# Distances kept in memory by column block, and the first steps of the main loop reordered

## The edit

Distances are stored by column block, so that each batch row's lines of one block lie together; all 16 tiles are stored, and sixteen transfers (four blocks by four quarters of the lines) bring them back once all are stored, half of them issued by SyncE and half by ScalarE. The scan waits by quarter. Weight pieces start two chunks of work later and seven instead of nine go beside the scan; the output weight's scaling moves from ScalarE's end of the block to the start of the main part. In front of the main loop group 0's B and C, their score and the projections of steps 0 and 1 come ahead of its step sizes.

```diff
@@ buffers in memory
-    dist = nc.dram_tensor("distances", (NB, T, S), F32, kind="Internal").ap()
+    dist = nc.dram_tensor("distances", (BLOCKS, NB, T, BI), F32, kind="Internal").ap()
...
-    dist_rows = dist.rearrange("b j i -> (b j) i")
+    dist_rows = dist.rearrange("g b j i -> (b j) g i")
@@ the programme of weight pieces inside the scan
+            FIRST, AHEAD = 2, CHUNKS // 2 - 2
+
+            def in_programme(k):
+
+                return 2 * FIRST <= k < 2 * (FIRST + AHEAD)
...
-            def copy_rows(engine, n, blocks):
+            quarter = T // 4
+
+            def reload(engine, q, blocks):

                 for g in blocks:
-                    for b in range(PAIR):
-                        row = 32 * QUAD[g] + n * PAIR + b
-                        engine.dma_start(Dk[row:row + 1, CHUNK * g:CHUNK * g + T, :],
-                                         ds[T * b:T * b + T, n % 2, BI * g:BI * g + BI]).then_inc(dist_in[g], 16)
+                    first = CHUNK * g + quarter * q
+                    engine.dma_start(Dk[32 * QUAD[g]:32 * QUAD[g] + 32, first:first + quarter, :],
+                                     dist[g, :, quarter * q:quarter * q + quarter, :]).then_inc(dist_in[q], 16)
...
-            groups = ((0, 5), (5, 10), (10, NT - 2))
-            straight = NT - groups[-1][1]
@@ SyncE
                         sp.wait_ge(a_root, n + 1)
-                        sp.dma_start(dist_rows[n * P:n * P + P, :], ds[:, n % 2, :]).then_inc(dist_out[n % 2], 16)
-
-                    def reload(first, end):
-
-                        for par in range(2):
-                            sp.wait_ge(dist_out[par], 16 * len(range(par, end, 2)))
-                        for g in range(BLOCKS):
-                            sp.dma_start(Dk[32 * QUAD[g] + PAIR * first:32 * QUAD[g] + PAIR * end, CHUNK * g:CHUNK * g + T, :],
-                                         dist[PAIR * first:PAIR * end, :, BI * g:BI * g + BI]).then_inc(dist_in[g], 16)
+                        sp.dma_start(dist_rows[n * P:n * P + P], ds[:, n % 2, :].rearrange("p (g i) -> p g i", g=BLOCKS)
+                                     ).then_inc(dist_out[n % 2], 16)
...
-                        if n < NT - straight:
-                            store(n)
-                        else:
-                            sp.wait_ge(a_root, n + 1)
-                            copy_rows(sp, n, range(BLOCKS) if n < NT - 1 else range(2))
-                        for first, end in groups:
-                            if n == end + (0 if end == NT - straight else 1):
-                                reload(first, end)
+                        store(n)
+                    for par in range(2):
+                        sp.wait_ge(dist_out[par], 16 * NT // 2)
+                    for q in range(4):
+                        reload(sp, q, range(2))
...
-                    sp.wait_ge(a_root, NT)
...
-                        if c // 2 >= 1:
-                            store_piece(c // 2 - 1)
+                        if c // 2 >= FIRST:
+                            store_piece(c // 2 - FIRST)
                     look_ups(CHUNKS - 1, 1)
-                    store_piece(E)
-                    sp.wait_ge(up_out[0], 16 * (E + 1))
-                    for k in range(CR):
-                        sp.dma_start(cr[:, k], ctx_tiles[:, PAIR * k:PAIR * k + PAIR]).then_inc(ctx_in[k], 16)
-                    for i in range(E + 1, PIECES):
+                    assert CHUNKS // 2 - FIRST == AHEAD
+                    for i in range(AHEAD, PIECES):
                         store_piece(i)
+                        if i == E + 2:
+                            sp.wait_ge(up_out[0], 16 * (E + 1))
+                        if i >= E + 2 and (i - E) % 3 == 2 and i < E + 2 + 3 * CR:
+                            k = (i - E - 2) // 3
+                            sp.dma_start(cr[:, k], ctx_tiles[:, PAIR * k:PAIR * k + PAIR]).then_inc(ctx_in[k], 16)
@@ VectorE, the scan
-                        if r == 0 and k < BLOCKS:
-                            v.wait_ge(dist_in[k], 16 * (len(groups) + straight * PAIR))
+                        if s % quarter == 0 and s < T:
+                            v.wait_ge(dist_in[s // quarter], 16 * BLOCKS)
@@ ScalarE, the scan and the end of the block
-                    act.wait_ge(a_root, NT)
-                    copy_rows(act, NT - 1, range(2, BLOCKS))
+                    for par in range(2):
+                        act.wait_ge(dist_out[par], 16 * NT // 2)
+                    for q in range(4):
+                        reload(act, q, range(2, BLOCKS))
...
-                        if k // 2 <= E:
-                            (upper_half, lower_half)[k % 2](k // 2)
+                        if in_programme(k):
+                            (upper_half, lower_half)[k % 2](k // 2 - FIRST)
                     carry(CHUNKS - 2)
-                    upper_half(E + 1)
-                    for i in range(E + 1, PIECES):
+                    upper_half(AHEAD)
+                    for i in range(AHEAD, PIECES):
...
-                    act.wait_ge(w_turned, 2)
-                    for c in range(CT):
-                        act.activation(w_out[:, c, :], w_out[:, c, :], ACT.Copy, scale=nw[:, c:c + 1])
@@ TensorE, the scan
                             differences(k - 1)
+                        if in_programme(k):
+                            (raw_part, upper_part)[k % 2](k // 2 - FIRST)
+                        if k >= 1:
                             combine(k - 1)
-                        if k // 2 <= E:
-                            (raw_part, upper_part)[k % 2](k // 2)
-                    raw_part(E + 1)
-                    for i in range(E + 1, PIECES):
+                    raw_part(AHEAD)
+                    for i in range(AHEAD, PIECES):
@@ TensorE, in front of the main loop
                 warm(p_o1, 8)
+                bc_project(0, p_s)
                 dt_logits(0, p_t)
-                bc_project(0, p_s)
+                project(0)
+                score(0, p_s)
+                project(1)

                 for i in range(LAST):
-                    project(i)
+                    if i >= 2:
+                        project(i)
                     segments(i)
@@ ScalarE, in front of the main loop (dt_parts is split into dt_power and dt_logarithm)
                 act.activation(spare[:, :], eps1[:, :], ACT.Sqrt)
+                for c in range(CT):
+                    act.activation(w_out[:, c, :], w_out[:, c, :], ACT.Copy, scale=nw[:, c:c + 1])
                 root_1(slice(0, GT), 1)
...
-                dt_parts(0)
                 bc_take(0, p_s)
+                bc_tanh(0)
+                dt_power(0)
+                take_x(0)
+                tanh_z(0)
+                dt_logarithm(0)
+                tanh_x(0)
+                take_x(1)
+                tanh_z(1)
@@ VectorE, in front of the main loop
                 add_expanded(1)
+                ln_stats(1, "ln1").then_inc(sm["ln1_var"], 1)
+                bc_conv(0, p_s)
                 dt_begin(0, p_t)
-                ln_stats(1, "ln1").then_inc(sm["ln1_var"], 1)
+                bc_make(0)
+                conv(0)
+                make_g(0, p_s)
+                silu_z(0)
                 for _ in dt_finish(0):
                     pass
-                bc_conv(0, p_s)
-
-                for i in range(LAST + 2):
+                silu_x(0)
+
+                for i in range(1, LAST + 2):
```

More of the change, by code:

```diff
@@ L817, in _ @@
                     turned = bank[3][:, :].rearrange("p (r c) -> p r c", c=32)
-                    act.activation(nw[:, :], turned[:, TAPS + 1, 0:CT], ACT.Copy).then_inc(w_turned, 1)
+                    act.activation(nw[:, :], turned[:, TAPS + 1, 0:CT], ACT.Copy)
                     act.activation(cw[:, :, :], turned[:, 0:TAPS, 0:CT].rearrange("p k c -> p c k"), ACT.Copy, scale=0.5)
@@ L1186, in bc_project @@
                     o = 2 * INNER
+                    pe.wait_ge(sm["ln1_xt_v"], 2 * g + 2)
                     up, low_ = upper_rows(g), lower_rows(g)
@@ L1239, in bank_free @@
                     if i < 0:
+                        pe.wait_ge(sm["g_ready"], 1)
                         return
-                    if i == 0:
-                        pe.wait_ge(sm["g_ready"], 1)
                     if g == 0 and c in LATE:
@@ L1271, in segments @@
                         pe.wait_ge(sm["e_done"], i)
-                    else:
-                        pe.wait_ge(sm["bc_conv"], 1)
                     bank_free(i - 1)
@@ L1296, in between @@
                         [TURN_AT] if g == 3 else []) + (list(LATE) if g == 0 else [])
-                    if i == 0 or c in used:
+                    if c in used:
                         pe.wait_ge(sm["e_done"], i + 1)
-                    if i == 0:
-                        score(0, p_s)
                     if g == 0 and c in LATE:
@@ L1500, in ln_rows, with dt_power, dt_logarithm @@
                     ins.then_inc(sm[name + "_rows"], 1)
```

(22 more changed lines are left out.)

## The program it belongs to

```python
def _pairwise_euclidean(a, b):
    aa = jnp.sum(a * a, axis=-1)[:, None]
    bb = jnp.sum(b * b, axis=-1)[None, :]
    ab = a @ b.T
    return jnp.sqrt(jnp.maximum(aa + bb - 2.0 * ab, 0.0))
...
    def row_step(prev_row, d_row):
        first = d_row[0] + prev_row[0]
        def col_step(left, inp):
            d_ij, up, diag = inp
            r = d_ij + jnp.minimum(jnp.minimum(up, left), diag)
            return (r, r)
...
    conv = conv + conv_b[None, :, None]
    xBC_c = jnp.swapaxes(silu(conv), 1, 2)
...
    dt = jax.nn.softplus(dt_proj + dt_bias)
    h = dA[:, :, None, None] * h + dt_t[:, :, None, None] * x_t[..., None] * B_t[:, None, None, :]
    y_t = jnp.einsum('bhds,bs->bhd', h, C_t) + D_param[None, :, None] * x_t
```

## Where the time went without the edit

| | |
|---|---|
| median of 3 runs | 874.19 us (873.47 to 875.95) |
| the profiled execution: its time / its span | 872.41 us / 870.6 us |
| busy TensorE / VectorE / ScalarE / GpSimd | 739.9 / 644.0 / 440.5 / 442.1 us |
| mean granted TensorE clock | 0.943 |
| DMA | 66.53 MB in 67,082 packets |
| distance loop, up to the last clamp's end | 0 to 67.4 us |
| first slot of the scan | 98.29 us |
| first instruction of the main part's block | about 222.9 us |

### One profiled run, no edit

The page is one execution under the profiler, slowest core; times in us unless marked ns, Lnnn a source line. Parts: engine busy times, 40 slices in busy tenths (PEclk is TensorE's granted clock), DMA queues, the critical chain, the costliest instruction groups (busy, mean ns, idle before and its releaser), DMA issues.

```text
span 870.6 us, 16171 instructions
## 1 busy us (share of the span) xinstructions
PE 739.9 (85%) x5740; PEld 583.8 (67%) x5740; DVE 644.0 (74%) x1346; ACT 440.5 (51%) x881; POOL 442.1 (51%) x379
## 2 busy tenths in 40 slices
PE   6860087757768998999999999989889999999998
PEld 4650055524546786678877788778668878878987
DVE  6740278879668889998799989798998797444342
ACT  4850078847435544356454555743446445555533
POOL 6000000000135676679867898677678968443443
PEclk9986599988979999999999999999999999999999
DMA  7777604456601411111111111111022121000000
GB/s 253 176 177 227 145 15 139 137 178 198 218 12 38 134 38 36 51 37 39 36 38 37 38 50 38 28 35 38 25 85 87 37 86 49 1 25 2 25 26 25
DMA packets 67082, 66.53 MB, mean 76 GB/s; under 512 B 13158, under 2 KB 56235, under 8 KB 66748
## 3 DMA queue, kind: packets, MB, share of 16 engines
q1 hardware_dynamic: 66396, 61.09, 24.6%
q10 hardware_dynamic: 608, 4.42, 1.5%
HBM read 51.15 MB, written 12.85 MB: 74 GB/s over the span
## 4 chain that ended last, share of the span: by engine, by line
PE 46%; DVE 18%; issue 6%; POOL 2%; ACT 2%; POOLq 0%; DVEq 0%; ACTq 0%
PE bank L1344 9%; PE bank L1133 7%; PE bank L1134 6%; PE bank L1135 6%; DVE d_acc L1937 4%; PE bank L1332 3%; PE bank L1276 3%; PE bank L1288 2%; DVE d_xc L1954 2%; DVE d_y L1974 2%; PE bank L1405 1%; PE bank L1406 1%; PE bank L1407 1%; DVE d_zs L1947 1%; PE bank L1154 1%
## 5 line engine op out<-in xcount | busy, mean ns | idle before, releaser
L1937 DVE SCALAR_TENSOR_TENSOR d_acc<-bank,cw,d_acc 128x504 f32<-128x504 f32 (+2 forms) x192 | 140.7, 733 | 40.7 <-ACT d_acc L1549 35.6
L1709 POOL TENSOR_TENSOR d_steps<-d_da_s,tri 128x1024 fp32r<-128x1024 f32 x64 | 125.0, 1954 | 24.3 <-DVE d_da_s L1899 24.3
L1344 PE MATMUL bank<-w_out,d_yg 128*128 128x256 f32 x512 | 128.2, 393 | 0.0
L1730 POOL TENSOR_TENSOR d_yg<-d_y,d_zs 128x512 f32<-128x512 f32 x64 | 84.1, 1314 | 85.1 <-DVE d_y L1974 85.0
L1696 POOL MEMSET d_gate<- 128x4 f32 x1 | 0.1, 109 | 205.2 <-POOLq L337 205.2
L1721 POOL TENSOR_TENSOR d_M<-d_decay,d_G 128x512 f32<-128x512 f32 x64 | 87.3, 1364 | 33.2 <-PE bank L1332 19.0
L1344 PEld LDWEIGHTS bank<-w_out,d_yg 128*128 128x128 f32 x512 | 92.5, 190 | 14.4
L1549 ACT ACTIVATE d_acc<-bank,cb,cw 128x512 f32<-128x512 f32 x64 | 49.7, 777 | 82.5 <-PE bank L1135 82.4
L1750 POOL TENSOR_TENSOR d_steps<-d_th,d_steps 128x256 fp32r<-128x256 f32 x72 | 53.0, 757 | 72.2 <-ACT d_steps L1645 70.2
L1740 POOL TENSOR_TENSOR d_accq<-d_accq,d_ysq 128x512 f32<-128x512 f32 x60 | 79.2, 1321 | 0.1
L1133 PE MATMUL bank<-XA,w_in 128*128 128x512 f32 x164 | 70.0, 427 | 10.9 <-DVE d_acc L1937 10.0
(11 more groups left out here) (315 smaller groups left out, 1852.9 us busy)
## 6 DMA issues: line engine op xcount, KB each, us to landing
cr<-in_ctx_dram SPq DMA_DIRECT2D x32, 512.0 KB, 5.3
d_w_tile<-w_low SPq DMA_DIRECT2D x64, 256.0 KB, 2.6
w_raw<-in_L_attn_W_in_dram ACTq DMA_DIRECT2D x2, 2128.0 KB, 13.3
w_low<-a_ct SPq DMA_DIRECT2D x16, 256.0 KB, 2.4
w_in<-e_pair SPq DMA_DIRECT2D x16, 256.0 KB, 3.7
e_pair<-a_ct SPq DMA_DIRECT2D x9, 256.0 KB, 2.5
X<-in_x_dram SPq DMA_DIRECT2D x4, 512.0 KB, 7.8
cr<-in_L_ffn_W_dram SPq DMA_DIRECT2D x16, 128.0 KB, 2.5
```

The lines of the kernel that those rows point to most:

```text
L1344: mm = pe.matmul((p_o0, p_o1)[t // 2][:, half(t)], lhsT=yg[:, i % 2, P * t:P * t + P], rhs=w_out[:, c, :], start=(c == 0 and t % 2 == 0), ...
L1709: pool.tensor_tensor(steps[:, i % 2], da_s[:, g % 2, :, 2 * c:2 * c + 2].rearrange("p q (h o) -> p q h o", o=1).broadcast_to([P, 2 * GT, 2 ...
L1730: pool.tensor_tensor(yg[:, i % 2], y1[:, i % 2], zs[:, i % RING], ALU.mult).then_inc(sm["yg_done"], 1)
L1937: ins = v.scalar_tensor_tensor(a, p_x[:, :].rearrange(AL, t=T)[:, :, 0:T - back], cw[:, i % CT, k:k + 1], a, ALU.mult, ALU.add)
```

## Forecast, written ahead of the run

The prediction took the wait for distances before the scan, with the loop's stop ahead of it, and the main loop's serial start to bound the kernel. Its terms, 27 - 3 + 1 + 4 = 29 us, gave 845 us, range 837 to 854.

## Timing with the edit

New time over old: 0.949, so faster.

The changed kernel takes 829.22 us (827.59 to 830.89, four runs) against 873.83 us of the kernel before beside it: ratio 0.949, 95% interval 0.9459 to 0.952. The profiled execution has a span of 827.0 us. It is faster by 44.6 us; the forecast was 845 us in a range from 837 to 854, so the direction held and the size did not.

What follows compares the result with a forecast made beforehand.

Steps and rivals of the forecast that it cites:

- the scan's start: Wait for distances after the last clamp: first quarter back near 71 us, so the scan starts about 27 us earlier.
- one reload inside the loop stopped it by holding SyncE's queue: Distance loop: the first reload held SyncE's queue 6.62 us and with it the next context load; the loop stood 7.89 us.
- 256 B pieces were what made reloads slow, and 4 KB runs the cure: Reloads: all pieces were 256 B; with distances stored by block a reload moves 4 KB runs, 512 in all.
- The third reload's 15.33 us for 2,048 pieces: Before the scan: the third reload, in 256 B pieces, held SyncE's queue for 15.33 us more.
- the 41 ns for each piece: First reload: 2,560 pieces in 6.62 us over 16 engines give about 41 ns each, so 1.3 us per store.
- stores of 256 B pieces pace the loop at 3 us, last clamp near 63: Distance loop: 512 pieces instead of 128 pace it at about 3 us instead of 2.7, last clamp near 63 us.
- a stop for the expert weights inside the scan takes 3 us off: Scan: expert weights queue behind the reloads beside the big projection weight, needed four chunks in; one stall costs 3 us.
- moving the output weight's scaling away from ScalarE's end of the block gives 1 us: Block's end: ScalarE loses the output weight's scaling, worth about 1 us.
- the new order in front of the loop gives 4 us: Before the main loop: step 1's projection pulled ahead removes VectorE's 3.24 us idle; GpSimd's segments start later; 4 us counted.
- The way to slower: Distance loop: 256 B stores cost 3.8 us per 512 pieces, loop over 100 us, time about 880 us; chance 0.02.

## Review

### Why the prediction was wrong: direction right, two terms of the sum mis-sized

The main cause of the 44.6 us is the transfers' schedule. It brings the scan's first slot 34.6 us forward (63.71 instead of 98.29 us), and the VectorE chain behind it passes that on. The layout of the distances is not the cause: with the same schedule and distances kept by row the kernel took 830.11 us instead of 829.22. Two parts of the schedule were shown by putting them back, one at a time, on a variant of 820.20 us (the changed kernel with its weight pieces starting later in the scan). A reload of five tiles inside the distance loop, with distances by row, stopped VectorE for 7.57 us again, made the last clamp 9.7 us later and cost 13.2 us, of which 9.4 us stand at the scan's first slot. The big projection weight issued ahead of the reloads made the wait for distances 18.33 us instead of 7.33 and cost 10.6 us. How the 30.90 us of wait in the kernel before divide among the projection weight, the row copies, the slow reload beside them, and the new split of the reloads over two issuing engines and four waits was not tried.

Two terms of the sum failed: the scan's start, forecast 27 us earlier, came 34.6 us earlier, and the scan, forecast 3 us longer, was 2.3 us shorter.

Point by point:

- **That one reload inside the loop stopped it by holding SyncE's queue.** That the reload made the stop is right, and shown: put back, 6.54 us of issue gave 7.57 us of stop. The next context load was issued 5.8 us late, but how much of the stop is the held queue and how much the DMA engines' time for the 2,560 pieces was not separated.
- **That 256 B pieces were what made reloads slow, and 4 KB runs the cure.** Wrong. With distances kept by row, 8,192 pieces of 256 B reloaded in the new schedule, the scan started at 63.98 us and the kernel took 830.11 us: no difference in time that can be measured. The third reload's 15.33 us for 2,048 pieces, which the forecast read as the price of pieces, began 2.3 us after ScalarE had issued the projection weight (two transfers of 2,128 KB). That this load slowed it is likely, but no run shows it alone; in the changed kernel, too, two of SyncE's issues took 5.61 and 5.90 us beside that load. The same doubt falls on the 41 ns for each piece taken from the first reload, which ran beside context loads.
- **That stores of 256 B pieces pace the loop at 3 us, last clamp near 63.** This is the first failed step. The loop kept 2.7 us and the last clamp ended at 56.4. The 384 pieces more of a store cost about 12 ns each of one engine, an estimate from the DMA share of 0.85 instead of 0.75, and that fits beside the loads. This term alone is 6.6 us of the miss; the 7.27 us from clamp to scan were forecast as 8.
- **That a stop for the expert weights inside the scan takes 3 us off.** The second failed step. The stop came, with 8.88 us, but the kernel before, whose weight pieces began with the first chunk and not four chunks in, had one of 7.51 us at the same weights, which the forecast did not look for; what counts is the difference, 1.4 us. It is on the path: with the weight pieces started later in the scan the stop went and the kernel took 820.20 us, 9.0 us less.
- **What the forecast left out: the pace of the scan.** Moving TensorE's weight piece ahead of the combining products, into its wait for ScalarE's signs, brought a chunk from 3.76 to 3.42 us. Put back alone, it cost 5.2 us by the medians. So the scan was 2.3 us shorter where 3 us longer was forecast.
- **That moving the output weight's scaling away from ScalarE's end of the block gives 1 us.** From the end of the scan to the main part 1.7 us were gained, near enough; the move was not tried by itself. It seems to have brought something more: before, TensorE stood idle for 3.74 us ahead of the main part, while ScalarE finished its scaling, and its ten warming products, whose results nobody uses, then took 4.15 us; now it stands 0.51 us and they take 2.59 us. TensorE's granted clock was 0.66 of full speed on average from 223 to 228 us before, a mix of its two levels of 1.2 and 2.4 GHz, and 1.00, so 2.4 GHz, from 184 to 188 us after. These are the rows of TensorE's timelines, before and after:

```profile
223.19 0.37 PE L1141 MATMUL bank<-Hd,ones 32*128 32x512 f16 x1 [3.74 <-POOL d_gate L1696]
...
223.72 4.15 PE L1126 MATMUL bank<-w_in,later 128*128 128x512 f32 x10
```

```profile
184.58 0.37 PE L1136 MATMUL bank<-Hd,ones 32*128 32x512 f16 x1 [0.51 <-POOL d_gate L1703]
...
185.10 2.59 PE L1121 MATMUL bank<-w_in,later 128*128 128x512 f32 x10
```

- **That the new order in front of the loop gives 4 us, since VectorE then runs through.** Right in sum: 4.5 us from the main part's start to loop step 2. But VectorE does not run through: step 1's convolution comes 7.7 us earlier behind the main part's start, without the wait of 3.24 us, and two operations later VectorE waits 3.03 us for TensorE. About 3.2 us are the order's, shown by putting it back (833.57 us, 4.4 us slower by the medians); the rest goes with the warming products.
- **The way to slower, 256 B stores at 3.8 us each,** did not come: a store cost the loop nothing that shows.

By the leads: forecast 29 us (27 for the scan's start, -3, +1, +4), found 43.1 us up to loop step 2 (34.6, 2.3, 1.7, 4.5). Of the 14.1 us between, 7.6 are the scan's start and 5.3 the scan.

The Trainium skill, page "DMA: Bandwidth & Descriptors", section "Issuing engines are not separate DMA queues", says that DMAs from different issuing engines run on the same 16 DMA engines and interleave. The trace agrees: with the projection weight issued by ScalarE ahead of the reloads, SyncE waited 11.0 us longer for its last store (12.6 instead of 1.6 us).

### What to carry to other kernels

Before a slow transfer is put down to its small pieces, look at what is in flight beside it and what the issuing queue is made to hold: here the order of transfers gave, as far as the time shows, all that the new layout was meant to give. A large load that nobody needs yet belongs behind the short transfers that the next stage waits for, and no bulk transfer belongs on the queue that feeds a running loop. When a stop is forecast for the changed kernel, look for the same stop in the kernel before and price only the difference.

### What the runs showed of the hardware

Pieces of 256 B were cheaper than expected. Stores into memory in 512 pieces instead of 128 left a loop that already used 0.75 of the DMA engines' time at the same pace, with a share of 0.85. The Trainium skill, page "DMA: Bandwidth & Descriptors", section "Specifications", gives 512 B as the least size of a transfer at full rate; a cost is visible here in the share, but none in the time. The second surprise is how long a store can hang: 128 KB in 512 pieces, issued within half a microsecond of two transfers of 2,128 KB from another queue, kept its waiter for 12.6 us. Whether a store in 128 pieces would hang as long was not tried.
